# Reordering a routed-expert kernel: logits behind the tokens, a convolution inside step 0, table parts in another order

**Profile.** One profiled execution on the slowest core, in us unless ns is written; L12 is line 12 of the kernel. 1 busy time (PEld: TensorE's weight loads), 2 busy tenths in 40 slices (PEclk: granted clock), 3 DMA queues, 4 the chain that ended last, 5 costly groups with the idle time before them and its releaser, 6 DMA issues. The chain is left out here.

```text
span 87.7 us, 1406 instructions; the slowest of 8 cores (85.1 to 87.7 us)
## 1 busy us (share of the span) xinstructions
PE 75.2 (86%) x442; PEld 35.4 (40%) x442; DVE 48.3 (55%) x184; ACT 31.6 (36%) x83; POOL 29.0 (33%) x55
## 2 busy tenths in 40 slices
PE   0049999979999999969993999999996999999980
PEld 0016478868875533152520233323322226143360
DVE  4588744359315697853676136856760563454640
ACT  6023425240111635545464333353332240533420
POOL 5256120003200300650415902399509993000000
PEclk9999999999999999999999999999999999999998
DMA  1336621810000000369990018989920000010002
GB/s 30 107 93 176 166 64 23 203 25 0 0 0 7 0 0 15 116 182 238 190 220 15 15 62 220 101 93 231 206 60 0 0 0 0 0 60 0 0 0 60
DMA packets 7999, 6.52 MB, mean 74 GB/s; under 512 B 3128, under 2 KB 5944, under 8 KB 7992
## 3 DMA queue, kind: packets, MB, share of 16 engines
q1 hardware_dynamic: 7992, 6.44, 32.9%
HBM read 6.11 MB, written 0.33 MB: 73 GB/s over the span
## 5 line engine op out<-in xcount | busy, mean ns | idle before, releaser
L791 PE MATMUL bank<-xst,w 64*128 64x512 f32 x64 | 33.4, 634 | 0.0
L607 DVE TENSOR_TENSOR g_buf<-s_buf,bank 128x512 f32<-128x512 f32 x31 | 21.3, 688 | 21.3 <-ACT s_buf L444 18.4
L444 ACT ACTIVATE s_buf<-bank 128x512 f32<-128x512 f32 x31 | 18.5, 598 | 26.6 <-PE bank L791 26.5
L797 PE MATMUL bank<-x_d,w 64*128 64x512 f32 x48 | 23.0, 617 | 0.9 <-POOL x_d L356 0.9
L356 POOL TENSOR_TENSOR x_d<-xst,disp 128x512 f32<-128x512 f32 x12 | 15.5, 1311 | 13.6 <-DMA disp<-dispatch 10.6
L817 PE MATMUL bank<-g_buf,w 128*64 128x512 f32 (+1 forms) x64 | 16.8, 604 | 0.0
L791 PEld LDWEIGHTS bank<-xst,w 64*128 64x128 f32 x64 | 11.1, 195 | 10.0 <-DVE g_buf L607 7.3
L797 PEld LDWEIGHTS bank<-x_d,w 64*128 64x128 f32 x48 | 7.6, 186 | 6.4 <-issue 4.7
L797 PE MATMUL bank<-xst,w 64*128 64x512 f32 x16 | 9.2, 692 | 0.0
L817 PEld LDWEIGHTS bank<-g_buf,w 128*64 128x64 f32 x64 | 3.2, 134 | 12.2 <-issue 10.6
L328 POOL TENSOR_TENSOR rstd<-spread,minus_half 128x2 f32<-128x2 f32 x4 | 2.8, 696 | 13.1 <-DVE spread L484 13.0
(11 more groups left out here) (119 smaller groups left out, 86.4 us busy)
## 6 DMA issues: line engine op xcount, KB each, us to landing
disp<-dispatch SPq DMA_DIRECT2D x2, 640.0 KB, 10.5
w<-in_L_ffn_w SPq DMA_DIRECT2D x8, 128.0 KB, 3.5
disp<-dispatch SPq DMA_DIRECT2D x2, 512.0 KB, 9.0
disp<-dispatch SPq DMA_DIRECT2D x2, 384.0 KB, 5.8
w<-in_L_ffn_w SPq DMA_DIRECT2D x1, 512.0 KB, 4.9
disp<-dispatch SPq DMA_DIRECT2D x4, 128.0 KB, 3.0
disp<-dispatch SPq DMA_DIRECT2D x2, 256.0 KB, 4.8
xs<-in_x SPq DMA_DIRECT2D x2, 128.0 KB, 2.1
```

What stands on the lines that cost most here:

```text
L444: nc.scalar.activation(s_buf[:, e, :], ps_h1[e][:, :], ACT.Silu).then_inc(silu_done, 1)
L607: nc.vector.tensor_tensor(g_buf[:, n % 2, e, :], s_buf[:, e, :], ps_h2[e][:, :], ALU.mult).then_inc(hidden_made, 1)
L791: nc.tensor.matmul(ps_h1[e][:, :], w12[gate, i, :], xst[gate, q, :], start=True, stop=True).then_inc(h1_made, 1)
L797: nc.tensor.matmul(ps_h2[e][:, :], w12[up, i, :], right, start=True, stop=True).then_inc(h2_made, 1)
```

**Old kernel.**

| | us |
|---|---|
| median of 3 runs | 90.13 (89.82 to 90.4) |
| the profiled execution's own time | 89.47 |
| its span, slowest core (the 8 cores: 85.1 to 87.7) | 87.7 |
| busy: TensorE 75.2, VectorE 48.3, ScalarE 31.6, GpSimd 29.0 | |
| mean of one expanding product (w by tokens, 64x512) | 0.634 |
| table part (disp) of 640 KB, issue to landing, median | 10.5 |
| table part of 128 KB | 3.0 |

**Reference program.**

```python
def reference(x, ...):                       # x: (32, 16, 16, 64), float32
    x = x + _L0_conv_ref(_ln_c(x), ...)      # per image: covariance pooling by 5 Newton-Schulz steps,
                                             # two small 3x3 convolutions of a 1x1 map, sigmoid gate y * x
    t = _to_tokens(x)                        # 256 tokens of 64 channels for each image
    t = t + _L0_ffn_ref(_ln_t(t), ...)
    return _from_tokens(t, x)

def _L0_ffn_ref(x, gate_w, gate_b, w1, w2, w3):     # 16 experts, hidden 128
    logits = jnp.einsum('bsd,de->bse', x, gate_w) + gate_b
    probs = jax.nn.softmax(logits, axis=-1)
    top_probs, top_idx = jax.lax.top_k(probs, 2)
    top_probs = top_probs / jnp.sum(top_probs, axis=-1, keepdims=True)
    dispatch = jnp.sum(jax.nn.one_hot(top_idx, 16) * top_probs[..., None], axis=-2)
    h1 = jnp.einsum('bsd,edh->bseh', x, w1)
    h2 = jnp.einsum('bsd,edh->bseh', x, w2)
    hidden = jax.nn.silu(h1) * h2
    expert_out = jnp.einsum('bseh,eho->bseo', hidden, w3)
    return jnp.einsum('bseo,bse->bso', expert_out, dispatch)
```

**Patch.** Logits of pair 0 stand directly behind its tokens, and their second half alone waits for the second half of the tokens. Pair 1's first small convolution (CONV1) is issued between the two experts of step 0; one product of the warming kind less is issued ahead of step 0, and one less in step 0. Pair 1's token normalising is issued between the two experts of step 2, and its places, shares and first two experts one step earlier. The table is read in smaller parts, with rows 2 and 3 of pair 0 behind rows 3 and 4 of pair 1. The kept projections are weighed in steps 8, 9, 11 and 12, summed by VectorE instead of GpSimd, and gathered and stored two steps later. In the last step the right half comes first, both halves of the last projection go to banks of their own, and VectorE adds them to the sums of the steps before.

```diff
@@ -35,7 +35,8 @@
 W_PARTS = 2
 W_EXPERTS = E // W_PARTS
-DISPATCH_PARTS = ((slice(PLAIN, PLAIN + 1), slice(PLAIN + 1, EP), slice(0, PLAIN)), (slice(0, 1), slice(1, 3), slice(3, EP)))
+DISPATCH_PARTS = ((slice(PLAIN, PLAIN + 1), slice(PLAIN + 1, PLAIN + 2), slice(PLAIN + 2, EP), slice(0, 2), slice(2, PLAIN)),
+                  (slice(0, 1), slice(1, 3), slice(3, 5), slice(5, EP)))
 EPS_C, EPS_T = 1e-6, 1e-5
...
-    CONV1_BIAS.1 CONV1.1 RELU.1 WARM.1 LOGITS.0 KEEP_LOGITS.0 TOP.0 PLACES.0 SHARE.0 FIRST.0 WEIGHTS.0
+    LOGITS.0 KEEP_LOGITS.0 TOP.0 PLACES.0 SHARE.0 FIRST.0 WEIGHTS.0
 """.split()
-LATE = {"CONV2_BIAS": 0, "CONV2": 0, "TANH": 0, "GATED0": 0, "RESIDUAL0": 0, "GATED1": 0, "RESIDUAL1": 0,
-        "TOKEN_STATS0": 0, "TOKEN_AGGREGATE0": 1, "TOKEN_STATS1": 1, "TOKEN_AGGREGATE1": 1, "TOKEN_INVERSE0": 0, "TOKEN_INVERSE1": 0,
-        "TOKEN_CENTRE0": 1, "TOKEN_CENTRE1": 2, "TOKEN_NORMALISE0": 2, "TOKEN_NORMALISE1": 2, "TOKENS0": 2, "TOKENS1": 2,
-        "KEEP_TOKENS_LEFT": 2, "KEEP_TOKENS_RIGHT": 2, "LOGITS": 3, "KEEP_LOGITS": 3, "TOP": 3, "PLACES": 4, "SHARE": 4, "FIRST": 4,
-        "WEIGHTS": 4}
+LATE = {"CONV1_BIAS": 0, "CONV1": 0, "RELU": 0, "CONV2_BIAS": 0, "CONV2": 0, "TANH": 0, "GATED0": 0, "RESIDUAL0": 0, "GATED1": 0,
+        "RESIDUAL1": 0, "TOKEN_STATS0": 0, "TOKEN_AGGREGATE0": 1, "TOKEN_STATS1": 1, "TOKEN_AGGREGATE1": 1, "TOKEN_INVERSE0": 0,
+        "TOKEN_INVERSE1": 0, "TOKEN_CENTRE0": 1, "TOKEN_CENTRE1": 1, "TOKEN_NORMALISE0": 2, "TOKEN_NORMALISE1": 2, "TOKENS0": 2,
+        "TOKENS1": 2, "KEEP_TOKENS_LEFT": 2, "KEEP_TOKENS_RIGHT": 2, "LOGITS": 3, "KEEP_LOGITS": 3, "TOP": 3, "PLACES": 3, "SHARE": 3,
+        "FIRST": 3, "WEIGHTS": 4}
+BETWEEN = ("CONV1_BIAS", "CONV1", "RELU", "TOKEN_NORMALISE0", "TOKEN_NORMALISE1")
+WEIGH_AT = (8, 9, 11, 12)
 AT_DISPATCH = (1, 5)
-AT_GATHER, AT_UNTRANSPOSE, AT_FINISH = 3, 4, 5
-RIGHT_BANKS = (7, 0)
+AT_GATHER, AT_UNTRANSPOSE, AT_FINISH = 5, 6, 7
+TABLE_ORDER = (((0, 0), (0, 1), (0, 2), (0, 3)), ((1, 0), (1, 1), (1, 2), (0, 4), (1, 3)))
 def stage_order():
...
-        late = [(name, 1) for name in LATE]
+        def late(n, between):
+            return [(name, 1) for name in LATE if LATE[name] == n and (name in BETWEEN) == between]
...
@@ -250,7 +257,7 @@
             return bank[((5, 7), (6, 7))[c][h]][:, 2 * P:4 * P].rearrange("p (i e) -> p i e", e=P)
         dispatch_psum = bank[6][0:E * J, 0:P]
-        ps_sum, ps_last = bank[5], bank[4]
+        ps_sum, ps_last = bank[5], (bank[2], bank[4])
         columns = [slice(h * TOK // 2, (h + 1) * TOK // 2) for h in range(2)]
         def y_psum(n):
@@ -288,14 +295,15 @@
                 sp.dma_start(dispatch[q].rearrange("e j p -> (e j) p"), dT[:, q, :]).then_inc(dispatch_out[q], 16)
                 sp.wait_ge(dispatch_out[q], 16)
-                for own, arrived in zip(DISPATCH_PARTS[q], disp_in[q]):
+                for turn, i in TABLE_ORDER[q]:
+                    own = DISPATCH_PARTS[turn][i]
                     for e in range(2):
-                        sp.dma_start(disp[halves[1 - e], q, own, :], dispatch_v[e, q, own, :].partition_broadcast(HALF)).then_inc(arrived[e], 16)
+                        sp.dma_start(disp[halves[1 - e], turn, own, :], dispatch_v[e, turn, own, :].partition_broadcast(HALF)).then_inc(disp_in[turn][i][e], 16)
             sp.wait_ge(o_made, 1)
             sp.dma_start(out_v[:, 0, :], o_buf[:, 0, :]).then_inc(o_out[0], 16)
-            for h in range(2):
+            for h in (1, 0):
                 own = slice(h * P, (h + 1) * P)
-                sp.wait_ge(o_made, 2 + h)
+                sp.wait_ge(o_made, 3 - h)
                 sp.dma_start(out_v[:, 1, own], o_buf[:, 1, own]).then_inc(o_out[1 + h], 16)
             for arrived in o_out:
                 sp.wait_ge(arrived, 16)
@@ -336,13 +344,6 @@
                     pool.wait_ge(first_weighed, 2 * (c + 1))
                     nc.gpsimd.tensor_tensor(dtok[:, c].rearrange("p e j -> p j e"), first[:, c, 0], first[:, c, 1], ALU.add).then_inc(dispatch_made, 1)
-            def accumulate(n):
-                pool.wait_ge(weighed, n + 1)
-                if n > 1:
-                    pool.wait_ge(accumulated, n - 1)
-                nc.gpsimd.tensor_tensor(acc[:, 0, :], acc[:, 0, :] if n > 1 else t_buf[:, 0, :], t_buf[:, n, :], ALU.add).then_inc(accumulated, 1)
             def scale(n):
                 if own_part(n):
@@ -358,13 +359,10 @@
             for stage, c in order:
                 stage_of(stage, c)
             for n in range(STEPS - 2):
-                for stage, c in late:
-                    if LATE[stage] == n:
-                        stage_of(stage, c)
+                for stage, c in late(n, False):
+                    stage_of(stage, c)
                 if n + 2 >= PLAIN:
                     scale(n + 2)
-                if EP - 1 <= n < EP + PLAIN - 2:
-                    accumulate(n - EP + 2)
         @block.scalar
         def _(act):
@@ -422,13 +420,13 @@
             def silu_last_half(h):
-                nc.scalar.activation(s_buf[:, 1, columns[h]], ps_h1[1][:, columns[h]], ACT.Silu).then_inc((silu_done, silu_last)[h], 1)
+                nc.scalar.activation(s_buf[:, 1, columns[h]], ps_h1[1][:, columns[h]], ACT.Silu).then_inc((silu_last, silu_done)[h], 1)
             def keep_last():
-                act.wait_ge(y_made, STEPS)
-                nc.scalar.activation(acc[:, 1, columns[0]], ps_sum[:, columns[0]], ACT.Copy).then_inc(last_left_kept, 1)
+                act.wait_ge(y_made, STEPS - 1)
                 nc.scalar.activation(acc[:, 1, columns[1]], ps_sum[:, columns[1]], ACT.Copy).then_inc(sum_right_kept, 1)
+                nc.scalar.activation(acc[:, 1, columns[0]], ps_sum[:, columns[0]], ACT.Copy).then_inc(sum_left_kept, 1)
             def silu(n):
                 for e in range(2):
@@ -438,12 +436,15 @@
                     if done >= 2:
                         act.wait_ge(hidden_made, done - 1)
                     if done == 2 * STEPS - 1:
+                        silu_last_half(1)
                         silu_last_half(0)
-                        silu_last_half(1)
                         break
                     nc.scalar.activation(s_buf[:, e, :], ps_h1[e][:, :], ACT.Silu).then_inc(silu_done, 1)
                     if e == 0 and n in AT_DISPATCH:
                         keep_dispatch(AT_DISPATCH.index(n))
+                    if e == 0:
+                        for stage, c in late(n, True):
+                            stage_of(stage, c)
             act.wait_ge(consts, 1)
             nc.scalar.activation(table[:], half[:], ACT.Silu).then_inc(table_loaded, 1)
@@ -600,9 +600,9 @@
                 if e == 0 and n >= 2:
                     dve.wait_ge(y_made, n - 1)
                 if done == 2 * STEPS - 1:
-                    nc.vector.tensor_tensor(g_buf[:, n % 2, e, columns[0]], s_buf[:, e, columns[0]], ps_h2[e][:, columns[0]], ALU.mult).then_inc(hidden_made, 1)
+                    nc.vector.tensor_tensor(g_buf[:, n % 2, e, columns[1]], s_buf[:, e, columns[1]], ps_h2[e][:, columns[1]], ALU.mult).then_inc(hidden_made, 1)
                     dve.wait_ge(silu_last, 1)
-                    nc.vector.tensor_tensor(g_buf[:, n % 2, e, columns[1]], s_buf[:, e, columns[1]], ps_h2[e][:, columns[1]], ALU.mult).then_inc(hidden_last, 1)
+                    nc.vector.tensor_tensor(g_buf[:, n % 2, e, columns[0]], s_buf[:, e, columns[0]], ps_h2[e][:, columns[0]], ALU.mult).then_inc(hidden_last, 1)
                 else:
                     nc.vector.tensor_tensor(g_buf[:, n % 2, e, :], s_buf[:, e, :], ps_h2[e][:, :], ALU.mult).then_inc(hidden_made, 1)
@@ -613,6 +613,11 @@
                         dve.wait_ge(own_part(n)[e], 16)
                 dve.wait_ge(y_kept, n + 1)
                 nc.vector.tensor_tensor(t_buf[:, n, :], t_buf[:, n, :], disp[:, 0, n, :], ALU.mult).then_inc(weighed, 1)
+                if n:
+                    dve.wait_ge(weighed, n + 1)
+                    if n > 1:
+                        dve.wait_ge(accumulated, n - 1)
+                    nc.vector.tensor_tensor(acc[:, 0, :], acc[:, 0, :] if n > 1 else t_buf[:, 0, :], t_buf[:, n, :], ALU.add).then_inc(accumulated, 1)
             def gather():
@@ -624,37 +629,35 @@
                 dve.wait_ge(acc_T, 1)
                 nc.vector.tensor_tensor(o_buf[:, 0, :], bank[6][:, 0:J * C], xs[:, 0, :], ALU.add).then_inc(o_made, 1)
-            def keep_last_right():
-                dve.wait_ge(y_last, 1)
-                nc.vector.tensor_copy(last_right[:, :], ps_last[:, columns[1]]).then_inc(last_right_kept, 1)
+            def keep_last(h):
+                dve.wait_ge((sum_left_kept, sum_right_kept)[h], 1)
+                dve.wait_ge(y_last, 2 - h)
+                nc.vector.tensor_tensor(last_sum[:, columns[h]], ps_last[h][:, columns[h]], acc[:, 1, columns[h]], ALU.add).then_inc(last_kept, 1)
             def finish_last(h):
                 own = slice(h * P, (h + 1) * P)
```

(80 more changed lines are left out.)

**Estimate beforehand.** TensorE sets the pace, so only its idle time and the work before step 0 and behind step 15 counted: 0.9 + 0.6 + 1.3 + 2.0 - 0.2 + 0.5 = 5.1 us, less about 0.4: 4.7, so 85.4 us (84.0 to 87.1).

**Effect.** The kernel now needs 6.0% less time.

The changed kernel took 84.60 us (median of 4 runs, 84.13 to 84.98), the kernel before 89.97 us, run beside it: a ratio of 0.9397 with a 95% interval from 0.9333 to 0.9461, 5.4 us less. The profiled execution took 84.71 us; its cores' spans are 81.3 to 82.9 us, before 85.1 to 87.7.

The account below looks back on a forecast made before the run.

Parts of the forecast that it names:

- The dispatch transpose: Step 5: TensorE's 1.49 us idle ends with places and shares one step earlier; one SiLU is delayed, so 1.3 us gained.
- The normalised tokens: Step 2: normalising between the step's two halves returns 0.6 us of the 0.90 us TensorE idles.
- The table: Step 11: smaller, reordered parts and an earlier chain remove TensorE's stall and its halves without overlap, about 2.0 us.
- The start: Before step 0: logits without convolution and warming ahead end about 1.1 us earlier; about 0.9 us stays.
- VectorE's sums: Kept projections' sums, moved to VectorE, fit its gaps of 0.7 us, at perhaps 0.2 us of cost.
- The end: Behind step 15: left sums no longer wait for a joint last product; final addition comes 0.5 us earlier.
- counter-case: First products: less warming keeps half pace four steps more, near 95 us; slower by over 1% given 0.03.

**Why the prediction was right in its sum, and where its steps missed.**

The prediction was 85.4 us, from 84.0 to 87.1; the kernel took 84.60 us. The main cause of the measured gain of 5.4 us (89.97 to 84.60) is that TensorE, which sets the pace, no longer waits for the routing of pair 1 and, but for 0.2 and 0.7 us on two cores, for its table, and that no core starts late: the first projection begins at 30.4 to 31.5 us instead of 31.0 to 33.2. The table is the largest single part: with the parts and the order of before put back alone, the kernel took 87.64 us, 3.1 us more (by the ratios to the kernel before, run beside each; so for all differences here). Putting the small convolution and its warming product back ahead of the logits, with the old wait for both halves of the tokens, cost 1.8 us (86.33 us), and putting places and shares back one step later 1.3 us (85.66 us). These prices add up to more than the whole gain, as the parts depend on each other: with the steps moved forward, the large table parts stall a step that they did not stall before.

- **The dispatch transpose: 1.3 us, right.** TensorE idled 1.49 us in step 5 for pair 1's dispatch weights, and making places and shares one step earlier was to take that away, less a delay of the SiLU. Measured, 1.3 us; with these stages alone put back, the wait of 1.49 us returned to the digit, and no later wait absorbed it.
- **The normalised tokens: 0.6 us, too small.** On all cores the way from the projection in step 2 to that in step 3 fell from 4.91 to 3.90 us, so 1.0 us came back: TensorE's idle 0.90 us is wholly gone, since the token products now find their rows ready when the projection ends. This was read from the two traces; it was not undone alone.
- **The table: mechanism right, price too small.** The prediction saw one stall of 2.0 us, in step 11, from bytes ahead of that step's row. In the trace of before, the interval around this stall exceeded a step of 2.93 us by 0.5 to 2.1 us, depending on the core. The smaller parts have a second use that the prediction did not see: all steps have moved forward, and with the large parts back, step 5 waits for a 384 KB part, GpSimd for 5.60 us of it, and with it pair 1's dispatch weights, queued behind. The interval from the projection in step 4 to that in step 5 then lasts 3.9 to 7.2 us instead of 3.6; on the core with 7.2 us TensorE's granted clock also fell to 0.50 behind its wait. So the table's 3.1 us are two stalls, in step 5 and step 11, in shares that differ from core to core.
- **The start: 0.9 us was the wrong size, and for the wrong reason.** The prediction counted the small convolution and two warming products (it was one, of two instructions) as work on the path. On cores whose products already ran at full pace, having that work ahead or not changed little: with it put back, the five quick cores began the first projection at 30.44 to 31.48 us, 31.1 on average, and the eight of the changed kernel in the same range, 30.9 on average. The loss was on other cores. In the kernel before, four of eight still ran the products of step 0 at half pace (0.85 us from one to the next, against 0.43) until about 29 us and began the first projection at 33.0 to 33.2 us, 2 us behind the others; and the slowest core sets the time. With that stage alone put back, three cores did so again, and they had the longest spans. With nothing but token and logit products there, no core of four kernels did (32 cores). With the eight one-column convolution products alone put there, three of eight did; with three dense warming products, none, though the delay was longer. The times of these last two kernels, 85.29 and 85.99 us, don't separate from the changed kernel's, so that the pace follows what is issued there is shown by the traces, one of each kernel, and its price only for the whole stage. Why the same products held up some cores and not others stays open.
- **VectorE's sums: 0.2 us, much too small.** The prediction let the sums of the kept projections, moved from GpSimd to VectorE, fit VectorE's gaps of 0.7 us. Alone a sum does last 0.69 us; while GpSimd scales tokens it lasts 1.64 and 1.65 us, and the product behind it, and then TensorE, come late, by 0.5 and 1.1 us on the slowest core. With the sums moved back to GpSimd alone, this delay was gone on all eight cores (11.7 us for four steps instead of 12.1 to 13.4), and the time was 83.76 us, 0.6 us less by the ratios, though the intervals overlap. The Trainium skill, in "SBUF — State Buffer", section "Who interferes with whom", says that a VectorE instruction with two SBUF inputs contends with a GpSimd instruction that reads SBUF, and that issue order decides who blocks. The trace agrees: the sums, issued while GpSimd was scaling, both ended 0.55 us after its row.
- **The end: 0.5 us, about right.** The last step's halves were to stop waiting for a joint last product. From the last full projection to the start of the last addition it is 3.72 us before and 3.39 after on the core with the longest span, the addition itself 0.36 and 0.29, so 0.4 us in all. This, too, was read from the two traces and not undone alone.

That the sum held is in part luck: the missed terms pull both ways (the start, the tokens and the table were worth more, the sums cost more), and the prices are not free of each other. The prediction's counter-case, a longer half pace from less warming, looked at the right place with the wrong sign: with two warming products less, the half pace ended earlier on the late cores, as the convolution had gone from between tokens and logits.

**What to carry to other kernels.**

When early stages are pulled forward, every transfer behind them has a new deadline: cut and order the parts by the step that needs them, and check steps that did not wait before. An elementwise operation does not fit a gap by its lone duration if GpSimd is at work then and both inputs lie in SBUF: look first for the same kind of row beside a busy GpSimd. And on several cores, read the start of a stage on all of them: the slowest one sets the time, and a term worked out on one core can be 0 on some and 2 us on others.

**What the hardware showed unexpectedly.**

The cores of one execution reached full pace 5 us apart, and the windows view does not show it. On core 2 of the kernel before, products of one shape begin 0.85 us apart and last 1.06 us at first, and from 29.28 on last 0.59 us, as in all later steps, where they begin 0.43 us apart:

```profile
26.85 1.06 PE L791 MATMUL bank<-xst,w 64*128 64x512 f32 x1
...
27.70 1.06 PE L791 MATMUL bank<-xst,w 64*128 64x512 f32 x1
...
28.57 0.87 PE L791 MATMUL bank<-xst,w 64*128 64x512 f32 x1
...
29.28 0.59 PE L791 MATMUL bank<-xst,w 64*128 64x512 f32 x1
```

Yet the windows view (stretch, us, busy time of the engines, PEclk, DMA share, GB/s) has a granted clock of 1.00, 2.4 GHz, in this stretch:

```profile
27.00:28.00 1.00, 1.00 (x6) 0.49 (x4) 0.75 (x7) 0.00 (x0) 0.00 (x0) 1.00 0.06 16
```

The trace's own entries of the granted clock explain this. The first entry of core 2 begins at 29.13 us and is full clock; ahead of it the trace has none, and the view prints 1.00 where there is none. On cores 1, 3 and 7, also late, the first entry begins at 29.11 to 29.28 us, on the four quick cores at 23.9 to 24.8 us, each time where the pace of the rows rises. So the early 1.00 is no measured clock, and the start-to-start times of equal rows tell the pace. Where entries stand, the view shows a fall: with the table's parts and order as before put back alone, core 0 after its wait in step 5 reads 0.50, and its products last 1.06 us again:

```profile
47.00:48.00 1.00, 1.00 (x4) 0.13 (x2) 0.17 (x1) 0.00 (x1) 1.00 (x2) 0.50 0.01 2
```

The Trainium skill, in "TensorE: Matmul & The Clock Gate", section "What's actually happening", has two levels, 1.2 and 2.4 GHz, set by how busy the engine has been. The factor of two in the rows and the entries at the rise agree with that; that the clock stood at 1.2 GHz ahead of the first entry is inferred from the pace. Before the pace rose late, TensorE had been issuing one-column products between the denser ones; on the four quick cores the same products stood there, but the pace rose ahead of them or among them, at 23.9 to 24.8 us.
